# LoRA products of an NF4 feed-forward layer split over four column groups of the array

## The diff under test

Instead of one sum over all chunks with 80 columns of A, chunk k is multiplied with 32 columns of A into partitions 32(k mod 4) and up of the bank, so that four partial sums stand in the four column groups. ScalarE copies the 128 rows to `zs`, and one product with the 0/1 matrix `fold` (128 x 80, loaded by a new DMA at the head of the stage) adds them and puts the sum three times into the bank. The fold of z stands in the middle of up(0), that of z2 behind part 0 of down(0). ScalarE copies the quarters in the places in which it made the copies of z and z2 before (step 0, and `z2_step`); the copy to float16 and VectorE's remainder stand behind all bends of step 0 for z, and in step `z2_step + 2` for z2.

```diff
+        zs, fold = sb("zs", [P, TOK]), sb("fold", [P, LK])
...
+            nc.sync.dma_start(fold[:], io["fold"][:]).then_inc(fold_loaded, 16)
             unpack["load"](AHEAD)
...
+            def take_quarters(n, bank):
+
+                act.wait_ge(quarters_done, n + 1)
+                A(zs[:], bank[:, 0:TOK], ACT.Copy).then_inc(quarters_taken, 1)
...
-            run_steps([bends[0], (0, 1, lora_z), *bends[1:], (0, 2, lambda n, q, i: lora_high(n + 1, q, i)),
-                       by_step(hidden_step, HJ, hidden), (-z2_step, 1, lora_z2), by_step(out_step, KC, output)])
+            run_steps([bends[0], (0, 1, lambda n, q, i: take_quarters(0, acc[1])), *bends[1:], (0, 1, lora_z), (0, 2, lambda n, q, i: lora_high(n + 1, q, i)),
+                       by_step(hidden_step, HJ, hidden),
+                       (-z2_step, 1, lambda n, q, i: take_quarters(1, acc[0])), (-z2_step - 2, 1, lora_z2), by_step(out_step, KC, output)])
...
-            run_steps([limits[0], (0, 1, lambda t, q, i: low_z(z_high, z_acc, z, z_ready)), *limits[1:],
+            run_steps([*limits, (0, 1, lambda t, q, i: low_z(z_high, acc[1][0:LK, 0:TOK], z, z_ready)),
                        (0, 2, lambda n, q, i: lora_low(n + 1, q, i)),
-                       (-z2_step, 1, lambda t, q, i: low_z(z2_high, z2_acc, z2, z2_ready))])
+                       (-z2_step - 2, 1, lambda t, q, i: low_z(z2_high, acc[0][0:LK, 0:TOK], z2, z2_ready))])
...
+            def quarters(bank, a, x, count):
+
+                for k in range(count):
+                    g = 32 * (k % 4)
+                    last = mm(bank[g:g + 32, 0:TOK], a[:, k, 0:32], x[:, k], start=(k < 4), stop=(k >= count - 4))
+                last.then_inc(quarters_done, 1)
+
+            def fold_quarters(n, bank, done):
+
+                if n == 0:
+                    pe.wait_ge(fold_loaded, 16)
+                pe.wait_ge(quarters_taken, n + 1)
+                mm(bank[0:LK, 0:TOK], fold[:], zs[:], start=True, stop=True).then_inc(done, 1)
+
             def lora_z():
                 pe.wait_ge(a_loaded, 16)
-                for k in range(KC):
-                    last = mm(z_acc, la[:, k], xt[:, k], start=(k == 0), stop=(k == KC - 1))
-                last.then_inc(z_done, 1)
+                quarters(acc[1], la, xt, KC)
...
                 for k in range(KC):
+                    if j == 0 and k == KC // 2:
+                        fold_quarters(0, acc[1], z_done)
                     mm(y, w[:, k * P:(k + 1) * P], xt[:, k], start=(k == 0), stop=False)
...
                     last.then_inc(used, 1)
+                    if n == 0 and part == 0:
+                        fold_quarters(1, acc[0], z2_done)
                     if part == 0:
...
-            for j in range(HJ):
-                last = mm(z2_acc, la2[:, j], x2[:, j], start=(j == 0), stop=(j == HJ - 1))
-            last.then_inc(z2_done, 1)
+            quarters(acc[0], la2, x2, HJ)
             for n in range(KC):
                 down(n)
```

More of the change, by code:

```diff
@@ L1077, in nf4_forward @@
         acc = [pb(f"acc{i}", [P, HALF]) for i in range(2)]
-        z_acc, z2_acc = acc[1][0:LK, 0:TOK], acc[0][0:LK, 0:TOK]
-        (a2_loaded, b2_loaded, b_high, b_ready, eye_ready, z_done, z_high, z_ready, relu_ready,
+        zs, fold = sb("zs", [P, TOK]), sb("fold", [P, LK])
+        (a2_loaded, b2_loaded, b_high, b_ready, eye_ready, fold_loaded, quarters_done, quarters_taken, z_done, z_high, z_ready, relu_ready,
          z2_done, z2_high, z2_ready, down_done, o_ready) = (sem(n) for n in (
-            "a2_loaded b2_loaded b_high b_ready eye_ready z_done z_high z_ready relu_ready "
+            "a2_loaded b2_loaded b_high b_ready eye_ready fold_loaded quarters_done quarters_taken z_done z_high z_ready relu_ready "
             "z2_done z2_high z2_ready down_done o_ready").split())
@@ L1139, in lora_high @@
                 A(dst, src, ACT.Copy, scale=SL).then_inc(b_high, 1)
+            def take_quarters(n, bank):
+                act.wait_ge(quarters_done, n + 1)
+                A(zs[:], bank[:, 0:TOK], ACT.Copy).then_inc(quarters_taken, 1)
             def lora_z(t, q, i):
                 act.wait_ge(z_done, 1)
-                A(z[:], z_acc, ACT.Copy, scale=WU / SL).then_inc(z_high, 1)
+                A(z[:], acc[1][0:LK, 0:TOK], ACT.Copy, scale=WU / SL).then_inc(z_high, 1)
             def lora_z2(t, q, i):
                 act.wait_ge(z2_done, 1)
-                A(z2[:], z2_acc, ACT.Copy, scale=WU / SL).then_inc(z2_high, 1)
+                A(z2[:], acc[0][0:LK, 0:TOK], ACT.Copy, scale=WU / SL).then_inc(z2_high, 1)
             def hidden(j, q, i):
@@ L1360 @@
         "dla": chunks(pad_rows(thrice(A["L1_ffn_w_down_lora_a"].T).T, HJ * P)), "dlb": thrice(A["L1_ffn_w_down_lora_b"]),
+        "fold": np.kron(np.ones((4, 3), f), np.eye(32, dtype=f))[:, :LK].copy(),
         "bu": c(pad_rows(A["L1_ffn_b_up"], HJ * P).reshape(HJ, P).T), "bd": c(A["L1_ffn_b_down"].reshape(KC, P).T),
```

## What the kernel has to compute

```python
# D = 1024, H = 2752, R = 16
w_up = dequant_nf4(w_up_codes, w_up_absmax, (H, D)).T
y1 = x1 @ w_up + b_up + x1 @ w_up_lora_a @ w_up_lora_b
x2 = relu(y1)
w_down = dequant_nf4(w_down_codes, w_down_absmax, (D, H)).T
y2 = x2 @ w_down + b_down + x2 @ w_down_lora_a @ w_down_lora_b
h = h + y2
```

## The kernel as it stood

| | |
|---|---|
| Profiled execution | 592.76 us, span 591.0 on the slowest core |
| Spans of the cores | 582.5 to 591.0 us, granted clock 0.933 to 0.941 |
| PE busy | 463.3 us (78%) |
| DVE, ACT, POOL busy | 374.2 (63%), 256.1 (43%), 220.0 us (37%) |
| PE busy, 456 to 500 us | 44.00 of 44 us, granted clock 1.00 |
| PE busy, 430 to 439 us | 1.11 of 9 us |
| Product z, 16 passes | 264.77 us, 7.75 us long |

### Profiler output for the unedited kernel

How to read it: one execution, slowest core, us unless ns; L and a number is a source line. 1 busy time by engine, 2 the same in 40 slices (tenths; PEclk the granted TensorE clock), 3 DMA queues, 4 the chain that set the end, 5 groups by cost and what they waited for, 6 DMA issues and landing times.

```text
span 591.0 us, 4323 instructions; the slowest of 8 cores (582.5 to 591.0 us)
## 1 busy us (share of the span) xinstructions
PE 463.3 (78%) x1436; PEld 245.6 (42%) x1436; DVE 374.2 (63%) x455; ACT 256.1 (43%) x274; POOL 220.0 (37%) x120
## 2 busy tenths in 40 slices
PE   0017649879748889959995987959949999999996
PEld 0014244434324335434542543525514555555553
DVE  2699996695969943234866687777767776662000
ACT  0010314355364210014765786777776666652000
POOL 0176343696665725000233334334424343233000
PEclk9999769989969899989998988987979999999999
DMA  4999949960050400009566656674666665760000
GB/s 107 316 339 276 142 72 171 290 190 0 1 143 0 120 0 2 0 0 245 125 172 159 174 156 156 172 169 141 173 174 167 155 175 151 170 155 14 15 14 14
DMA packets 28054, 77.01 MB, mean 130 GB/s; under 512 B 4192, under 2 KB 9696, under 8 KB 27952
## 3 DMA queue, kind: packets, MB, share of 16 engines
q1 hardware_dynamic: 25424, 73.59, 47.1%
q0 software_dynamic: 2608, 3.15, 3.9%
HBM read 77.14 MB, written 2.73 MB: 135 GB/s over the span
## 4 chain that ended last, share of the span: by engine, by line
PE 30%; issue 14%; POOL 6%; DMA 2%; ACT 1%; SPq 0%; POOLq 0%
PE nf_acc L1233 21%; PE nf_acc L1216 5%; POOL w_attn L306 4%; PE nf_acc L1251 3%; POOL un_pool L306 2%; DMA un_pool<-in_absmax 1%; PE nf_acc L1238 1%; DMA nf_codes<-in_codes 1%; ACT nf_work L281 1%; SPq L265 0%; PE nf_acc L1242 0%; PE nf_acc L1220 0%; ACT nf_x L1156 0%; ACT nf_o L1163 0%; SPq L260 0%
## 5 line engine op out<-in xcount | busy, mean ns | idle before, releaser
L295 DVE SCALAR_TENSOR_TENSOR nf_work<-nf_codes,nf_work 128x1024 f32<-128x1024 int32 (+1 forms) x126 | 143.8, 1174 | 76.7 <-ACT nf_work L281 76.4
L1014 PE MATMUL ly_pO<-w_attn,ly_xnt 128*128 128x512 f32 x256 | 117.5, 618 | 13.7 <-ACT ly_xnt L851 6.6
L281 ACT ACTIVATE nf_work<-nf_work,offs 128x1024 f32<-128x1024 f32 (+1 forms) x126 | 124.5, 1039 | 3.4 <-DVE nf_work L295 3.4
L1216 PE MATMUL nf_acc<-w_gu,w_attn 128*128 128x410 f32 x256 | 96.9, 533 | 16.2 <-ACT nf_x L1156 16.2
L306 POOL TENSOR_TENSOR w_attn<-w_attn,un_pool 128x1024 f32<-128x1024 f32 (+1 forms) x28 | 63.7, 2276 | 118.3 <-DVE w_attn L295 114.9
L1014 PEld LDWEIGHTS ly_pO<-w_attn,ly_xnt 128*128 128x128 f32 x256 | 50.5, 200 | 76.5 <-issue 65.3
L281 ACT ACTIVATE nf_work<-nf_codes,offs 128x1024 f32<-128x1024 int32 (+1 forms) x42 | 45.3, 1078 | 81.8 <-DMA nf_codes<-in_codes 81.8
L1216 PEld LDWEIGHTS nf_acc<-w_gu,w_attn 128*128 128x128 f32 x256 | 50.5, 200 | 59.9 <-issue 59.9
L306 POOL TENSOR_TENSOR un_pool<-un_pool 128x1024 f32<-128x1024 f32 (+1 forms) x18 | 40.2, 2236 | 72.2 <-DVE un_pool L295 72.2
L1233 PE MATMUL nf_acc<-nf_x,un_pool 128*128 128x410 f32 x176 | 62.1, 507 | 0.0
L1233 PE MATMUL nf_acc<-nf_x,w_attn 128*128 128x410 f32 x176 | 62.1, 507 | 0.0
(11 more groups left out here) (171 smaller groups left out, 479.7 us busy)
## 6 DMA issues: line engine op xcount, KB each, us to landing
un_pool<-in_absmax SPq DMA_DIRECT2D x76, 256.0 KB, 4.6
nf_codes<-in_codes SPq DMA_DIRECT2D x34, 512.0 KB, 5.4
w_attn<-in_aw SPq DMA_DIRECT2D x16, 512.0 KB, 14.9
w_attn<-in_am SPq DMA_DIRECT2D x8, 512.0 KB, 19.2
nf_codes<-in_codes SPq DMA_DIRECT2D x8, 384.0 KB, 5.3
un_pool<-in_absmax SPq DMA_DIRECT2D x16, 192.0 KB, 3.7
w_gu<-in_am SPq DMA_DIRECT2D x4, 512.0 KB, 21.4
un_pool<-in_codes SPq DMA_DIRECT2D x4, 512.0 KB, 6.8
```

Of the source, the lines that this page charges most:

```text
L281: nc.scalar.activation(work[:, 0:n], (codes if i == 0 else work)[:, 0:n], ACT.Prelu, scale=scale, bias=offs[:, i:i + 1], alpha=leak).then_ ...
L295: nc.vector.scalar_tensor_tensor(out=(slots[u % len(slots)] if last else work)[:, 0:n], in0=codes[:, 0:n], scalar=offset, in1=work[:, 0:n] ...
L1014: last = mm(o[:, half], x[:, k], w_attn[n // 2][:, k, HALF * half:HALF * (half + 1)], start=(k == 0), stop=(k == KC - 1))
L1216: mm(y, w[:, k * P:(k + 1) * P], xt[:, k], start=(k == 0), stop=False)
```

## Measured

Slower: a run takes 0.9% more time than it did.

The changed kernel takes 601.51 us (median of 17 runs, 598.43 to 607.82; one more on record took 595.59) against 596.73 us before (16 runs, 592.02 to 604.27): ratio 1.009, 95% interval 1.0061 to 1.0119. It is slower, by less than 2%. The profiled execution has a span of 599.7 us, on core 1; PE is busy 452.4 us (75%), 10.9 us less than before, at a granted clock of 0.927 (core 3 before: 0.933).

The account below looks back on a forecast made before the run. ScalarE's fixed order, paced by the arrival of the codes, was taken to bound the kernel: z2 ready near 476.7 instead of a last-product start near 472.5 gives +4.2 us, carried through the tail to 601.0 us, range 596.0 to 605.0.

Parts of the forecast that it names:

- +4.2 us from z2's first product to the last of down(0): Last product of down(0): could start near 472.5 before, z2 ready near 476.7 after the change; the tail moves with it.
- The gain becomes a wait: Behind part 0 of down(0): TensorE done near 449.2, then waits for ScalarE's copy of the quarters until about 462.0.
- The quarters: z2's products in four column groups: finished near 443.5, sized at 4.4 us, where the 44 passes took 17.27 us before.
- Which of the two copies ends last: End of down(0): fold, residual and 14 products done about 473.4 to 475.5, z2 ready after its final copy near 476.7.
- Nothing at the head: First product, z: ScalarE waits 6.78 us for codes, so a shorter product hurries nothing; extra transfer and copy cost a few tenths.
- The other side: ScalarE's steps come several microseconds earlier, or the slowest core stands elsewhere in its order: about 591 us.
- the 12 us: z2's product on TensorE: apparent gain of about 12 us out of 17 if four column groups run together.

## Afterwards

### Why the prediction was right, and where its terms were off

**The main cause.** The change makes z2's products faster (17.35 to 6.01 us on core 1), but ScalarE, which must copy their result, works through a fixed list and reaches that copy 22.8 us after the products start, against 22.6 before. TensorE waits 9.9 to 12.6 us for it, and behind it stand the new fold and, two steps later in the list, a second copy. That puts 4.0 us more between z2's start and the last product of the first output chunk, down(0) (33.3 to 37.3 us, means of eight cores). From there on TensorE has no more waits, the rest of the span is 118.8 and 118.7 us, and the 4 us arrive at the end: 596.73 to 601.51 us, ratio 1.009 (1.0061 to 1.0119). With the same products and nothing changed but the steps of the two copies (28 and 29 instead of 30 and 32) and of the outputs (three steps earlier), the kernel took 585.36 us, 0.9846 (0.9796 to 0.9897) of the time before.

**Predicted: 601.0 us, +4.2 us from z2's first product to the last of down(0).** Measured 601.51 and +4.0. (Its 4.2 us on top of 597.18 give 601.4; it said 601.0.) The medians differ by 4.8 us; what makes the other 0.8 is not shown. The start of z2's products was 2.3 us later in the changed kernel's profile than in that of the kernel before (436.3 and 434.0 us), but 1.3 of it was there before the stage's first product, and variants with the same head started z2 at 433.7 and 434.1 us.

**That the two agree so closely is in part luck.** From z2's start to ScalarE's copy the prediction had 22.3 us, and it took 22.9. From there until z2 was ready it had 15.2 us, read from one core of the kernel before, and it took 14.05 (13.7 to 14.7). The last product then came 0.4 us later still (means of the eight cores). The three errors, +0.6, -1.2 and +0.4 us, all but cancel.

**The gain becomes a wait.** The prediction said that TensorE would be done with the quarters and with part 0 of down(0) long before ScalarE copies the quarters, and wait some 12.8 us. It waited 11.66 us on core 1. That the speed of the products was without value is shown by undoing over half of the gain alone: with the column groups one after the other z2 took 12.66 us, and from its start to the last product of down(0) it was 37.1 us, against 37.3.

**The quarters were sized too short.** The prediction had 4.4 us for them; they took 6.01. Four passes do run in the time of one, but the engine had stood idle for 11.48 us before. The granted clock was 0.50 from 443.7 to 447.1 us, the level of 1.2 GHz, and 1.00 from 447.4 on; the loads up to 447.09 are 0.68 us apart, those behind 0.34 to 0.37. Timeline of PEld, the loads of the weights, on core 1 of the changed kernel (x4 is one round of four passes):

```profile
446.41 0.23 PEld L1214 LDWEIGHTS nf_acc<-nf_x,nf_la 128*32 128x32 f32 x4 [0.46 <-issue]
447.09 0.16 PEld L1214 LDWEIGHTS nf_acc<-nf_x,nf_la 128*32 128x32 f32 x4 [0.46 <-issue]
447.46 0.14 PEld L1214 LDWEIGHTS nf_acc<-nf_x,nf_la 128*32 128x32 f32 x4 [0.21 <-issue]
447.81 0.14 PEld L1214 LDWEIGHTS nf_acc<-nf_x,nf_la 128*32 128x32 f32 x4 [0.21 <-issue]
```

The same in the kernel before, core 3, one pass of 80 columns each:

```profile
443.82 0.15 PEld L1251 LDWEIGHTS nf_acc<-nf_x,nf_la 128*80 128x80 f32 x1 [0.20 <-issue]
...
444.17 0.15 PEld L1251 LDWEIGHTS nf_acc<-nf_x,nf_la 128*80 128x80 f32 x1 [0.20 <-issue]
```

The error had no effect on the end, as it only shortened the wait. The Trainium skill, TensorE: Matmul & The Clock Gate, Part 3: Packing small matmuls, gives 2.38x for three column tiles of 32. This trace shows the overlap fully for four: a round of four in 0.34 to 0.35 us at the full clock, the distance of single passes of 80 columns before.

**Which of the two copies ends last.** The prediction had the products of down(0) done 1.2 to 3.3 us before z2 was ready for the last one, and took z2's readiness for the end of the sum. Measured they are level: on core 1 z2 is ready at 480.54 and the product starts at 480.59, and so on cores 0, 2 and 4, while on cores 3, 5, 6 and 7 z2 is ready 0.6 to 0.8 us ahead of its product. Two terms were mis-sized. The fold, the adding of the residual h and 28 passes were put at 11.4 us and, for the lower clock, up to 2.1 more; they took 1.66 + 1.91 + 10.21 = 13.8 us on core 1, since the clock had fallen to half in the wait, and 0.85 + 1.05 + 9.81 us on the same core where both copies and the outputs were early and no wait stood in front. And z2 was ready 14.05 us after the copy of the quarters instead of 15.2. So both paths hold the 4 us. With the first copy early alone the kernel took 600.6 us and the wait, 14.11 us on core 1, had moved in front of the last product; with the second copy one step earlier z2 was ready 5.7 us before its product and the way from z2's start to that product, at a lower clock, was 38.0 us. Only moving both shortened it, to 23.3 us (cores 0 to 3). The clock alone cannot be the cause: in the changed kernel the last product came at most 0.8 us after z2 was ready, and a higher clock of TensorE could have saved no more than that.

**Nothing at the head.** Predicted: ScalarE waits for the first codes there, a shorter z hurries nothing and the additions cost a few tenths. With z alone in quarters z2 started at 432.1 us, the way to the last product of down(0) took 33.7 and the rest 118.4 us (cores 0 to 3), against 434.2, 33.6 and 118.7 on the same cores before.

**The other side.** A time of about 591 us was named as the strongest opposite outcome, if half of the 12 us were kept. Nothing of it came, as ScalarE kept its pace: the waits of its bends end with a transfer of the codes (81.8 us in the whole kernel before) or with VectorE (3.4), not with TensorE, and it reached the copy 22.8 us after z2's products had begun, against 22.6 before.

The Trainium skill, TensorEngine Tiling (Array Packing), PSUM Bottleneck, says that after a 4x gain of TensorE the PSUM copy may become the bottleneck. This trace agrees, with a difference: the copy takes only 0.52 us; it is its place in ScalarE's order that costs, as TensorE waits 9.9 to 12.6 us for it.

### What to carry to other kernels

Before an engine's product is made faster, find the engine that takes its result and ask when it will get there by its own program order; if that time does not depend on the producer, the gain becomes a wait. A new hand-over (product, copy, fold, copy) needs each of its copies placed where the faster producer will want it, and then the next fixed tasks as well: here moving the two copies alone gained 14 us and lost 9 to 10 again at the first output, until the outputs were moved too. To see what a change is worth in a noisy time, cut each core's span at the two instructions around it and compare the pieces over all cores.

### What was not expected of the hardware

Products in neighbouring column groups overlap even when they are not interleaved: with the 5 or 6 chunks of one group first, then those of the next, z2's 44 passes took 12.66 us on core 1, where 44 passes of 80 columns took 17.35 before. The timeline of PEld, the loads of the weights, shows it in that variant at one of three seams, where two or three loads come in a pitch of 0.34 us in which there is otherwise one:

```profile
443.85 0.11 PEld L1215 LDWEIGHTS nf_acc<-nf_x,nf_la 128*32 128x32 f32 x1 [0.23 <-issue]
444.20 0.14 PEld L1215 LDWEIGHTS nf_acc<-nf_x,nf_la 128*32 128x32 f32 x3 [0.23 <-issue]
444.54 0.14 PEld L1215 LDWEIGHTS nf_acc<-nf_x,nf_la 128*32 128x32 f32 x2 [0.20 <-issue]
```

A wait also costs behind its end. After 14.11 us of idling in front of the last product of down(0) 16 passes took 7.83 us (granted clock 0.72 over the 8.2 us), and after 7.55 us in front of down(2) 8.13 us (0.71), against 5.68 at the full clock (1.00): 2.2 to 2.5 us each time.
